# Softmax normalisation read straight from PSUM, and a deeper first LayerNorm pipeline, in a fused attention and channel-mix layer

**Trace summary.** How to read it: one execution, slowest core, us unless ns; L and a number is a source line. 1 busy time by engine, 2 the same in 40 slices (tenths; PEclk the granted TensorE clock), 3 DMA queues, 4 the chain that set the end, 5 groups by cost and what they waited for, 6 DMA issues and landing times.

```text
span 1030.4 us, 13211 instructions; the slowest of 8 cores (1016.8 to 1030.4 us)
## 1 busy us (share of the span) xinstructions
PE 771.8 (75%) x4288; PEld 301.5 (29%) x4288; DVE 658.9 (64%) x836; ACT 437.9 (42%) x580; POOL 42.9 (4%) x83
## 2 busy tenths in 40 slices
PE   0116999969997868775586858672799679588998
PEld 0113444423332222221121222220233234233443
DVE  3463544545666777786577777777578788236487
ACT  3354323412336857564474847562244423121300
POOL 3100010000000000001200000000000100100100
PEclk9999999979999988888697979887799879889899
DMA  8951355300101111106811111112000300300533
GB/s 180 185 152 34 77 96 117 84 21 1 24 3 26 27 25 25 26 19 105 289 36 26 26 26 27 24 26 63 8 2 1 64 19 1 65 17 1 103 152 155
DMA packets 23683, 60.71 MB, mean 59 GB/s; under 512 B 3872, under 2 KB 5920, under 8 KB 23616
## 3 DMA queue, kind: packets, MB, share of 16 engines
q0 software_dynamic: 10816, 24.20, 12.1%
q1 hardware_dynamic: 11264, 31.47, 11.1%
q10 hardware_dynamic: 1536, 4.20, 1.8%
HBM read 47.26 MB, written 8.39 MB: 54 GB/s over the span
## 4 chain that ended last, share of the span: by engine, by line
PE 50%; DVE 24%; DMA 13%; ACT 7%; issue 4%; DVEq 0%; POOL 0%; SPq 0%; ACTq 0%; POOLq 0%
DVE denl L534 11%; PE psO L505 6%; DMA denl<-denl 6%; PE psO L402 5%; DMA xri<-x 5%; ACT er L491 5%; DVE denl L524 3%; PE psA L352 3%; PE psA L402 3%; PE psO L778 3%; PE psO L707 3%; PE psB L402 3%; PE psB L610 2%; PE psA L610 2%; PE psB L352 2%
## 5 line engine op out<-in xcount | busy, mean ns | idle before, releaser
L505 PE MATMUL psO<-er,vsb 128*64 128x512 bf16 (+3 forms) x640 | 195.3, 385 | 110.2 <-DVE ao L527 70.6
L491 ACT ACTIVATE er<-psA 128x1024 bf16<-128x1024 f32 (+1 forms) x160 | 150.1, 938 | 176.2 <-PE psA L479 136.9
L534 DVE RECIPROCAL denl<-denl 64x1024 f32<-64x1024 f32 x32 | 209.6, 6550 | 1.0
L513 PE MATMUL psO<-er,ones 128*64 128x512 bf16 (+3 forms) x640 | 200.9, 395 | 0.0
L491 ACT ACTIVATE er<-psB 128x1024 bf16<-128x1024 f32 (+2 forms) x160 | 136.1, 851 | 19.5 <-PE psB L488 9.4
L505 PEld LDWEIGHTS psO<-er,vsb 128*64 128x64 bf16 x640 | 49.0, 111 | 187.5 <-issue 180.3
L538 DVE TENSOR_TENSOR ao<-ao,denl 64x512 bf16<-64x512 bf16 x32 | 21.9, 684 | 112.1 <-DMA denl<-denl 112.1
L320 PE MATMUL psO<-idb,hs 128*128 128x128 bf16 x128 | 16.2, 306 | 73.6 <-ACT hs L305 71.2
L479 PE MATMUL psA<-qt,kt 64*128 64x512 bf16 (+1 forms) x160 | 62.9, 393 | 0.0
L474 PE MATMUL psA<-qt,kt 64*128 64x512 bf16 (+1 forms) x160 | 62.9, 393 | 0.0
L418 DVE TENSOR_TENSOR swp<-swp,sinb 128x2048 bf16<-128x2048 bf16 x16 | 19.6, 1225 | 66.0 <-DMA swp<-qraw 57.9
(11 more groups left out here) (132 smaller groups left out, 1246.2 us busy)
## 6 DMA issues: line engine op xcount, KB each, us to landing
xri<-x SPq DMA_DIRECT2D x16, 512.0 KB, 6.1
denl<-denl SPq DMA_DIRECT2D x32, 256.0 KB, 2.9
ax<-x POOLq DMA_DIRECT2D x16, 512.0 KB, 12.1
out<-ax SPq DMA_DIRECT2D x16, 512.0 KB, 2.6
swp<-qraw ACTq DMA_DIRECT2D x24, 128.0 KB, 2.3
swp<-qraw SPq DMA_DIRECT2D x24, 128.0 KB, 2.5
wa<-wq POOLq DMA_DIRECT2D x8, 256.0 KB, 13.6
wb<-wk POOLq DMA_DIRECT2D x8, 256.0 KB, 14.0
```

Of the source, the lines that this page charges most:

```text
L491: A("act", (lambda sreg=sreg, es=es, w=w: lambda sc: sc.activation(es[:, :].rearrange("p (a b) -> p a b", a=2)[:, :, 0:w], sreg[:, :].rear ...
L505: lambda t: t.matmul(psO[0:64, ocol + rel:ocol + rel + w], E_v[:, 1024 * J + 64 * h:1024 * J + 64 * h + 64], es[:, ecol:ecol + w], start=( ...
L513: lambda t: t.matmul(psO[64:128, ocol + rel:ocol + rel + w], ones128[:, 0:64], es[:, ecol:ecol + w], start=(J == 0), stop=(J == nJ - 1), t ...
L534: A("dve", lambda v: v.reciprocal(DENl[64:128, :], DENl[64:128, :]), reads=["denl"], writes=["denl"], name=f"rcp{p}_{ic}")
```

**Starting point.**

| quantity | value |
|---|---|
| median of 3 runs | 1034.55 us (1032.64 to 1036.74) |
| profiled execution | 1031.98 us, span of its slowest core 1030.4 us |
| spans of the eight cores | 1016.8 to 1030.4 us |
| PE / DVE / ACT busy | 771.8 / 658.9 / 437.9 us |
| reciprocal of the denominators (L534), 32 times | 209.6 us busy, 6550 ns each |
| its part in the chain that ended last | 11% of the span; DMA denl<-denl 6% |
| PE idle before psO (L505), ended by DVE ao L527 | 70.6 us |

**Task.**

```python
x = x + attn(layernorm(x), Wq, Wk, Wv, Wo, bo)
x = x + ffn(layernorm(x), W_r, W_k, W_v, mu_r, mu_k)

# attn: q, k with rope, causal
sim = einsum('bid,bjd->bij', q, k) * scale
attn = softmax(where(causal, sim, -inf))
out = einsum('bij,bjd->bid', attn, v) @ Wo + bo

# ffn
xr = mu_r * x + (1 - mu_r) * x_prev
xk = mu_k * x + (1 - mu_k) * x_prev
out = sigmoid(xr @ W_r) * (square(relu(xk @ W_k)) @ W_v)
```

**Change tried.** In the tail of a unit the three copies out of psO and the DMA that moved the reciprocals from partitions 64 to 127 down to partitions 0 to 63 are gone. The reciprocal reads psO, and the two multiplications take the sums from psO (partitions 0 to 63) and the reciprocals from partitions 64 to 127. The bank pair psO is thus read until the last multiplication. In the first LayerNorm, the second stage of a tile (square root and normalisation) is emitted two tiles behind the first stage and no longer one, the transposes three tiles behind and no longer two, and the normalised tiles go round four buffers and no longer three.

```diff
--- before.py
+++ after.py
@@ -369,15 +369,15 @@
           (lambda j=j, xr_=xr_: lambda g: g.dma_start(xr_[:, :], x_t[128 * j:128 * (j + 1), :]))(),
           writes=[f"xring{j % 4}"], is_dma=True, name=f"ldx{j}", batch=f"x{j // 2}")
         src = (lambda xr_=xr_: lambda: xr_[:, :])()
-        hdst = (lambda j=j: lambda: hscr[j % 3][:, :])()
-        args = (src, hdst, f"xring{j % 4}", f"hscr{j % 3}", f"ln1_{j}")
+        hdst = (lambda j=j: lambda: hscr[j % 4][:, :])()
+        args = (src, hdst, f"xring{j % 4}", f"hscr{j % 4}", f"ln1_{j}")
         ln_stage1(*args, sbase=8 * (j % 4))
         pend_s2.append((args, 8 * (j % 4)))
-        if len(pend_s2) > 1:
+        if len(pend_s2) > 2:
             a, sb_ = pend_s2.pop(0)
             ln_stage2(*a, sbase=sb_)
-        pend1.append((j, j % 3))
-        if len(pend1) > 2:
+        pend1.append((j, j % 4))
+        if len(pend1) > 3:
             jj, w_ = pend1.pop(0)
             tr_flush(jj, w_, B_h1t, "t1")
     for a, sb_ in pend_s2:
@@ -520,29 +520,17 @@
 
 
             def tail_maker(p=p, ic=ic, psO=psO, otokA=otokA, otokB=otokB):
+                A("dve", (lambda psO=psO: lambda v: v.reciprocal(
+                    DENl[64:128, :], psO[64:128, :]))(),
+                  reads=[otokA, otokB], writes=["denl"], name=f"rcp{p}_{ic}")
+                A("dve", (lambda p=p, ic=ic, psO=psO: lambda v: v.tensor_mul(
+                    B_ao[0:64, 2048 * p + 512 * ic:2048 * p + 512 * ic + 512],
+                    psO[0:64, 0:512], DENl[64:128, 0:512]))(),
+                  reads=[otokA, "denl", "h1t"], writes=["ao"], name=f"nmA{p}_{ic}")
                 at_sl = slice(512 * (ic % 2), 512 * (ic % 2) + 512)
-                A("dve", (lambda psO=psO: lambda v: v.tensor_copy(
-                    DENl[64:128, :], psO[64:128, :]))(),
-                  reads=[otokA, otokB], writes=["denl", otokA, otokB], name=f"cpD{p}_{ic}")
-                A("dve", (lambda p=p, ic=ic, psO=psO: lambda v: v.tensor_copy(
-                    B_ao[0:64, 2048 * p + 512 * ic:2048 * p + 512 * ic + 512],
-                    psO[0:64, 0:512]))(),
-                  reads=[otokA, "h1t"], writes=["aoU", otokA], name=f"cpOA{p}_{ic}")
-                A("dve", (lambda psO=psO, at_sl=at_sl: lambda v: v.tensor_copy(
-                    aotmp[0:64, at_sl], psO[0:64, 512:1024]))(),
-                  reads=[otokB], writes=[f"aot{ic % 2}", otokB], name=f"cpOB{p}_{ic}")
-                A("dve", lambda v: v.reciprocal(DENl[64:128, :], DENl[64:128, :]),
-                  reads=["denl"], writes=["denl"], name=f"rcp{p}_{ic}")
-                A("sync", lambda sy: sy.dma_start(DENl[0:64, :], DENl[64:128, :]),
-                  reads=["denl"], writes=["denl2"], is_dma=True, name=f"dmv{p}_{ic}")
-                A("dve", (lambda p=p, ic=ic: lambda v: v.tensor_mul(
-                    B_ao[0:64, 2048 * p + 512 * ic:2048 * p + 512 * ic + 512],
-                    B_ao[0:64, 2048 * p + 512 * ic:2048 * p + 512 * ic + 512],
-                    DENl[0:64, 0:512]))(),
-                  reads=["aoU", "denl2"], writes=["ao"], name=f"nmA{p}_{ic}")
-                A("dve", (lambda ic=ic, at_sl=at_sl: lambda v: v.tensor_mul(
-                    aotmp[0:64, at_sl], aotmp[0:64, at_sl], DENl[0:64, 512:1024]))(),
-                  reads=[f"aot{ic % 2}", "denl2"], writes=[f"aot{ic % 2}"], name=f"nmB{p}_{ic}")
+                A("dve", (lambda p=p, ic=ic, psO=psO, at_sl=at_sl: lambda v: v.tensor_mul(
+                    aotmp[0:64, at_sl], psO[0:64, 512:1024], DENl[64:128, 512:1024]))(),
+                  reads=[otokB, "denl"], writes=[f"aot{ic % 2}", otokB], name=f"nmB{p}_{ic}")
                 A("sync", (lambda p=p, ic=ic, at_sl=at_sl: lambda sy: sy.dma_start(
                     B_ao[64:128, 2048 * p + 512 * ic:2048 * p + 512 * ic + 512],
                     aotmp[0:64, at_sl]))(),
```

**Predicted.** VectorE's tail was taken to bound attention before the change, TensorE and ScalarE after it. The sum was 1034.5 - 69 (attention) - 5 (first head pair) + 19 (LayerNorm) = 980 us, range 956 to 1004 us.

**Outcome.** The kernel now needs 4.1% less time.

| | before | after |
|---|---|---|
| median | 1034.61 us (10 runs, 1032.08 to 1036.74) | 992.11 us (9 runs, 989.72 to 1022.84) |
| ratio | | 0.9585, 95% interval 0.957 to 0.9599 |
| spans of the cores | 1016.8 to 1030.4 us | 983.0 to 990.8 us |

The change makes the kernel 42.5 us faster. Some runs, the two longest of these nine among them, fall in a slower state of the chip: medians and ranges hold them, ratios do not.

A forecast was written before the change was run, and what follows sets the result against it.

The forecast's parts named there:

- VectorE's tail sets the pace; then TensorE and ScalarE do.: In attention, VectorE's 13.6 us tail gives way to TensorE and ScalarE: 47 us a head pair, not 54.4; 69 us less.
- psO is held for 8 us, TensorE waits some 4 us once a pair, and loses about 1 us at the lower clock.: In attention, psO held 8 us instead of 2 us: TensorE waits some 4 us a pair, loses about 1 us more.
- The LayerNorm part costs 19 us.: In the first LayerNorm, six batches' second loads wait for a normalisation 3.5 us later: 19 us more.
- Perhaps 5 us less in the first head pair: In attention's first head pair, copies of v queue behind shorter tails: perhaps 5 us less.
- The way it could have ended slower: Denser attention granted 1.2 GHz half the time: a pair 58 us, kernel about 1060 us; chance of slower 0.05.

**Why the prediction was right, and where its sizes were off.**

- **The main cause.** The measured 42.5 us are a gain of about 66 us in attention, less 20 us lost in the first LayerNorm, less a few microseconds elsewhere. The gain comes from the small transfer that moved the reciprocals between partitions: VectorE waited about 3.1 us for it in 29 of the 32 tails, and 8.2, 8.7 and 4.8 us in the three that fell beside the loads of Wo and x. From the second head pair on, a tail of 13.6 us followed directly on the one before, so those waits set the pace of attention. Four kernels, all with the changed LayerNorm, show it by their ratios to the kernel before. With copies and transfer it was 1.0213. With the copies dropped and the transfer kept it was 1.0044: VectorE worked 10 us less per head pair, and only 1.7% came of it. With the copies kept and the transfer avoided (the reciprocal writes to the other partitions itself) it was 0.9329, or 963.3 us, though VectorE worked as much as before, 41.35 us per head pair against 41.37 us. With both gone it was 0.9585.
- **"VectorE's tail sets the pace; then TensorE and ScalarE do."** Right. The forecast was 47 us a head pair and 69 us in all; measured were 47.6 us, and 66 us from the end of the first head pair to the output projection (409.6 us before, 343.7 us after). Some 12 of the 66 us are the three late transfers beside the loads, which the forecast did not name, but had in the measured length from which it started.
- **"psO is held for 8 us, TensorE waits some 4 us once a pair, and loses about 1 us at the lower clock."** Right in kind and size. The stall is 3.4 us and the granted clock in the 8 us behind it 0.79. In the run that kept the copies and had no transfer both are gone, TensorE was busy for 36.4 us a pair and not 37.8 us, and a pair is 3.9 us shorter. Over seven pairs that is 27 us which the change leaves lying: that kernel is the faster one, by 0.9585 to 0.9329 in the ratios to the kernel before. The dropped copies, which look like the saving, saved 1.7% as long as the transfer was there, and were a loss once it was gone. In the Trainium skill, the page "VectorE: DVE Perf Modes", section "Rules for kernel authors", advises either to take the slower rate of a read from PSUM or to copy to SBUF first where many operations follow. It weighs only rates; here the rates were the same (0.68 us for the multiplication and 6.56 and 6.55 us for the reciprocal from either memory) and the time until psO comes free decided.
- **"The LayerNorm part costs 19 us."** Right: with the LayerNorm part alone the kernel took 1053.9 us (ratio 1.0213), q's projection began 20.4 us later. With the single line undone that holds the second stage back by one more tile, the changed kernel took 969.9 us; with eight load buffers and the held-back stage it took 966.2 us. So the loop through the load buffers is shown as the cause, not only argued.
- **The mis-sized terms** explain the 12 us between 980 us and 992 us. "Perhaps 5 us less in the first head pair" was too much: from the start of q's projection to the tail that closes the first pair it was 226.8 us before and 225.3 us after, 1.5 us less. Ahead of that tail VectorE had waited 4.1 us for TensorE already in the kernel before, so shorter tails had little to give. The LayerNorm part cost about 2 us more than forecast, attention gave 3 us less, and the stages behind attention took 310.8 us where they had taken 304.4 us, which the sum had at nothing. These make 15 us on the profiled spans, which fell by 39.6 us where the medians fell by 42.5 us. The spans are of different cores (6 and 1), but the last term is no matter of the core: over all eight cores the stages behind attention took 303.0 us in the mean before and 309.0 us after, each core longer by 1.3 to 8.3 us. Of these 6 us, 2.7 lie in the output projection, in whose first 15 us the granted clock was 0.58 after the change and 0.74 before (core 1 in both), with TensorE busy throughout; 2.0 and 1.2 us lie in the first two products of the channel mix. Core 1 waited 17.3 us for the weights of the second of them, before 15.4 us. Why the low clock lasted longer and the weights came later, no run shows.
- **The way it could have ended slower**, a denser attention granted 1.2 GHz half of the time, did not come: with fewer stalls the granted clock was 0.96 in a pair after the change and 0.88 before. Trainium skill, "TensorE: Matmul & The Clock Gate", section "What's actually happening", has idleness as what lowers the clock and activity as what raises it. With that rule the head pairs agree: 0.88 with stalls of 4 to 5 us twice a pair, 0.96 with one of 3.4 us, 1.00 with none. The start of the output projection shows that little idleness alone does not tell the clock: ahead of it TensorE of core 1 was idle for 10.3 us after the change and 23.4 us before, and yet ran at 1.2 GHz for longer.

**What to carry to other kernels.**

Before dropping copies or a transfer from a chain on one engine, ask which of its pieces the engine merely waits through, and for how long each piece holds the buffer that another engine wants next: here a head pair of 54.5 us came down to 43.7 us without the 12 us of waiting for the transfer, and only to 52.8 us without 10 us of VectorE's work, and without the waiting the copies that freed the accumulator early paid for themselves. Where an engine writes its result on other partitions itself, no transfer is needed. In a ring of load buffers, a stage moved one iteration later frees its buffer later by that much, and the ring has to grow with it. The copies kept, the transfer avoided and the first LayerNorm as it was have not been run together; if the parts add up as they did here, that kernel would take about 963 - 21 = 942 us, an estimate.

**What the runs showed of the hardware.**

- VectorE took inputs and outputs on different partitions at no extra time: the reciprocal from partitions 64 to 127 to partitions 0 to 63 took 6.55 us, as in place. The multiplication with one input in PSUM at partition 0 and the other in SBUF at partition 64 took 0.68 us, as the one with both inputs in SBUF at partition 0. Trainium skill, "VectorE: DVE Perf Modes", section "Two Vector instructions with no wait between them", tells of a compiler back end that refuses such a multiplication when its two inputs in SBUF start at different partitions. One input in PSUM is no such case, and the run that kept the copies moved the reciprocal's output, and so kept both inputs of its multiplications at partition 0.
- A transfer of 256 KB within SBUF kept VectorE waiting 3.1 us when the queues were quiet, 8.2 us beside the loads of Wo, and up to 9.2 us beside those of x.
- TensorE, busy without a break from the first matmul of the output projection, stayed at 1.2 GHz for some 12 us after the change and some 8 us before (core 1); the granted clock over the first 15 us was 0.58 to 0.60 on all eight cores after the change.
